# A third value buffer and another order of ScalarE's work in a dense layer's first chunk

**Trace summary.** How to read it: one execution, slowest core, us unless ns; L and a number is a source line. 1 busy time by engine, 2 the same in 40 slices (tenths; PEclk the granted TensorE clock), 3 DMA queues, 4 the chain that set the end, 5 groups by cost and what they waited for, 6 DMA issues and landing times. The chain is left out here.

```text
span 1401.0 us, 21357 instructions
## 1 busy us (share of the span) xinstructions
PE 1256.7 (90%) x6241; PEld 881.2 (63%) x6241; DVE 765.6 (55%) x2026; ACT 451.1 (32%) x889; POOL 493.8 (35%) x594
## 2 busy tenths in 40 slices
PE   5879998988899999969799979669999999999975
PEld 3555555656688888856455546447777777777743
DVE  6668877833534343356445535835555555555556
ACT  1215544545533333223234422712222222222210
POOL 7003332324200000020300000957777777777720
PEclk9969999999999999989899989879999999999988
DMA  7798665501000000016643202076677666643257
GB/s 273 224 209 130 98 94 77 85 10 43 18 1 0 1 0 1 1 38 240 194 120 100 73 1 90 19 221 216 200 211 215 202 191 205 211 130 84 49 157 263
DMA packets 107295, 164.51 MB, mean 117 GB/s; under 512 B 24295, under 2 KB 56923, under 8 KB 107200
## 3 DMA queue, kind: packets, MB, share of 16 engines
q1 hardware_dynamic: 89824, 122.49, 33.2%
q0 software_dynamic: 15264, 38.69, 9.6%
q10 hardware_dynamic: 2112, 2.10, 0.4%
HBM read 122.43 MB, written 48.69 MB: 122 GB/s over the span
## 5 line engine op out<-in xcount | busy, mean ns | idle before, releaser
L1788 PE MATMUL experts_ps_gu<-experts_wgu,experts_xt 128*128 x636 | 226.0, 478 | 2.2 <-ACT experts_xt L1834 2.2
L921 DVE TENSOR_REDUCE att_mx<-att_ps 128x1 f32<-128x512 f32 (+3 forms) x240 | 151.8, 652 | 89.1 <-PE att_ps L721 53.3
L721 PE MATMUL att_ps<-stacks_ks,stacks_qs 96*128 96x512 f32 (+4 forms) x384 | 156.7, 476 | 29.7 <-PEq L165 16.2
L1917 POOL DMA_INDIRECT y_parts<-experts_y,moe_target x159 | 163.1, 1026 | 56.7 <-issue 37.5
L1911 POOL DMA_INDIRECT experts_x<-x_rows,moe_source x159 | 155.1, 976 | 58.3 <-issue 47.4
L1834 ACT ACTIVATE experts_xt<-experts_ps_x 128x256 f32<-128x256 f32 x159 | 60.9, 383 | 332.4 <-PE experts_ps_x L1777 326.5
L857 ACT ACTIVATE att_pt<-att_ps 128x1024 f32<-128x1024 f32 (+3 forms) x160 | 121.7, 764 | 133.8 <-PE att_ps L743 133.3
L1808 PE MATMUL experts_ps_y<-experts_wd,experts_ht 96*128 x636 | 163.7, 379 | 0.9 <-DVE experts_ht L1865 0.9
L1788 PEld LDWEIGHTS experts_ps_gu<-experts_wgu,experts_xt 128*128 128x128 f32 x636 | 108.2, 190 | 68.4 <-issue 34.9
L1865 DVE COPY experts_ht<-experts_ps_h 96x256 f32<-96x256 f32 x159 | 66.9, 421 | 119.4 <-PE experts_ps_h L1798 119.2
L721 PEld LDWEIGHTS att_ps<-stacks_ks,stacks_qs 96*128 96x128 f32 (+1 forms) x384 | 80.1, 213 | 81.8 <-issue 43.3
(11 more groups left out here) (224 smaller groups left out, 2225.3 us busy)
## 6 DMA issues: line engine op xcount, KB each, us to landing
experts_wgu<-L_ffn_w_gate_up SPq DMA_DIRECT2D x64, 352.0 KB, 3.4
stacks_qs<-q_parts SPq DMA_DIRECT2D x112, 128.0 KB, 3.2
stacks_ks<-k_parts SPq DMA_DIRECT2D x112, 128.0 KB, 3.4
experts_wd<-L_ffn_w_down SPq DMA_DIRECT2D x64, 192.0 KB, 4.0
combine_got<-y_parts SPq DMA_DIRECT2D x24, 512.0 KB, 8.8
v<-stacks_values SPq DMA_DIRECT2D x4, 1024.0 KB, 6.6
stacks_vs<-v SPq DMA_DIRECT2D x16, 256.0 KB, 6.0
dense_words<-codes SPq DMA_DIRECT2D x3, 1024.0 KB, 10.7
```

Source lines behind the costliest of these rows:

```text
L721: ins = pe.matmul(out, qs[a][z][0:rows_a, h, i * P:(i + 1) * P], ks[a][z][0:rows_a, h, 0:width(i)], start=a == 0, stop=a == last_part and ...
L921: dve.tensor_reduce(mx[:, hs[0]:hs[-1] + 1, i], ps_1[:, (u.n * ng + g) % 2, 0:len(hs) * width(i)] .rearrange("p (h w) -> p h w", h=len(hs) ...
L1788: ins = pe.matmul(ps_gu[:, u.bank, 0:2 * FE], xt[:, u.bank, k, :], at_place(wgu, u, k), start=k == 0, stop=k == KD - 1)
L1917: pool.indirect_dma_start(out=parts_dram[:, :], out_offset=bass.IndirectOffsetOnAxis(ap=target[:, n:n + 1], axis=0), in_=y[n % L][:, :], i ...
```

**Old kernel.**

| what | value |
|---|---|
| median of three runs | 1403.08 us (1400.89 to 1506.06) |
| span of the profiled execution | 1401.0 us |
| TensorE busy (matmul) | 1256.7 us, 90% |
| VectorE busy | 765.6 us, 55% |
| ScalarE busy | 451.1 us, 32% |
| GpSimd busy | 493.8 us, 35% |
| 300 to 350 us: TensorE busy, granted clock | 40.58 us, 0.93 |
| 350 to 400 us | 44.24 us, 1.00 |
| 400 to 450 us | 50.00 us, 1.00 |

**Reference program.**

```python
x = x + _L0_attn_ref(_layernorm(x, axis=-1), ...)
x = x + _L0_ffn_ref(_layernorm(x, axis=-1), ...)
...
Wg = dequant_nvfp4(gate_W_packed, gate_scales)     # [2048, 256]: table value of each code times its block's scale
Wu = dequant_nvfp4(up_W_packed, up_scales)
Wd = dequant_nvfp4(down_W_packed, down_scales)     # [256, 2048]
gate = jnp.einsum('th,nh->tn', xt, Wg)
up = jnp.einsum('th,nh->tn', xt, Wu)
gelu = jnp.tanh(0.7978845608028654 * (gate + 0.044715 * gate ** 3)) * gate * 0.5 + gate * 0.5
inter = gelu * up
out = jnp.einsum('tn,hn->th', inter, Wd)
```

**Change tried.** There is a third value buffer, allocated once the attention's memory is free; pieces from number 4 on go through all three. Pieces 2 and 3 are converted (ScalarE) and multiplied by their scales (GpSimd) in the last body of the attention, ahead of ScalarE's other work in it. Piece 2's high and low parts are made ahead of step 0. Within a step of the first chunk ScalarE's order was conversion of the next piece, high part of the one before, activation, rounding; it is now activation, conversion, rounding, high part.

```diff
-VALUES = 2
+VALUES = 3
...
-        self.value = [s.sbuf(f"value{z}", [P, KD, PIECE]) for z in range(VALUES)]
+        self.value = [s.sbuf(f"value{z}", [P, KD, PIECE]) for z in range(VALUES - 1)]
...
+    def add_value(self, s):
+        self.value.append(s.sbuf(f"value{VALUES - 1}", [P, KD, PIECE]))
+    def place(self, n):
+        return n % (VALUES - 1) if n < SCALED_BESIDE_ATTENTION else (n - SCALED_BESIDE_ATTENTION + VALUES - 1) % VALUES
+    def emptied(self, n):
+        return n - VALUES + (2 if n < SCALED_BESIDE_ATTENTION else 1)
...
     def convert(self, act, n):
         w, part = n % KINDS, n // KINDS
         act.wait_ge(self.codes.packed, -(-(n + 1) * PIECE // PER_UNIT))
-        wait(act, self.low_done, n - VALUES + 1)
-        act.activation(self.value[n % VALUES][:, :, :],
+        wait(act, self.low_done, self.emptied(n))
+        act.activation(self.value[self.place(n)][:, :, :],
...
# attention, one body for each unit u, the last has u.n == UNITS + 1
+        def scaled_at_end(u):
+            return range(n_decoded, n_scaled) if u.n == UNITS + 1 else ()
...
                 if piece_at(u, 0) is not None:
                     decoder.multiply(pool, piece_at(u, 0))
+                for n in scaled_at_end(u):
+                    decoder.multiply(pool, n)
...
             def body(u):
                 v = u.plus(-1)
+                for n in scaled_at_end(u):
+                    decoder.convert(act, n)
                 exps(v, 0)
...
# dense layer
-        def decoding(c, m):
-            if c:
-                return []
-            return [n for n in ([n_decoded, n_decoded + 1] if m == 0 else [n_decoded + 1 + m]) if n < decoder.n]
+        def splitting(c, m):
+            n = n_decoded + 1 + m
+            return n if c == 0 and n < decoder.n else None
+        def converting(c, m):
+            n = n_scaled + m
+            return n if c == 0 and n < decoder.n else None
...
# VectorE
-                for piece in decoding(c, m):
-                    if piece > n_decoded:
-                        decoder.low(dve, piece - 1)
+                if splitting(c, m) is not None:
+                    decoder.low(dve, splitting(c, m))
             for k in range(KD):
                 low_part(0, k)
+            decoder.low(dve, n_decoded)
...
# ScalarE
                 n, q = c * NM + m, m % RING
-                for piece in decoding(c, m):
-                    decoder.convert(act, piece)
-                    if piece > n_decoded:
-                        decoder.high(act, piece - 1)
                 act.wait_ge(gate_done, n + 1)
                 wait(act, gated, n - 1)
                 act.activation(gs[:, n % 2, :], ps_gu[:, gate_bank(n), :], ACT.Gelu_apprx_tanh).then_inc(acted, 1)
+                if converting(c, m) is not None:
+                    decoder.convert(act, converting(c, m))
                 act.wait_ge(gated, n + 1)
                 act.activation(inner_high[:, q, :], inner[:, q, :], ACT.Copy).then_inc(inner_high_done, 1)
+                if splitting(c, m) is not None:
+                    decoder.high(act, splitting(c, m))
             for k in range(KD):
                 copy_xt(0, k)
+            decoder.high(act, n_decoded)
...
+SCALED_BESIDE_ATTENTION = BESIDE_ATTENTION + 2
```

More of the change, by code:

```diff
@@ L450, in multiply @@
     def multiply(self, pool, n):
-        value = self.value[n % VALUES][:, :, :]
+        value = self.value[self.place(n)][:, :, :]
         pool.wait_ge(self.scale_loaded[n % 2], 16 * (n // 2 + 1))
@@ L459, in high @@
         act.wait_ge(self.multiplied, n + 1)
-        act.activation(self.high_parts[n][:, :, :], self.value[n % VALUES][:, :, :], ACT.Copy)\
+        act.activation(self.high_parts[n][:, :, :], self.value[self.place(n)][:, :, :], ACT.Copy)\
             .then_inc(self.high_done, 1)
@@ L465, in low @@
         dve.wait_ge(self.high_done, n + 1)
-        dve.tensor_tensor(self.low_parts[n][:, :, :], self.value[n % VALUES][:, :, :],
+        dve.tensor_tensor(self.low_parts[n][:, :, :], self.value[self.place(n)][:, :, :],
                           self.high_parts[n][:, :, :].bitcast(F32), ALU.subtract).then_inc(self.low_done, 1)
@@ L547, in attention @@
 def attention(nc, tag, x_sb, ident, ident_bf, mask_q, stacks, pitch, causal, scale, normed,
-              codes=None, decoder=None, n_decoded=0):
+              codes=None, decoder=None, n_decoded=0, n_scaled=0):
     hu, hd, rows = stacks.hu, stacks.hd, stacks.rows
@@ L665, in body @@
                 if decoder:
-                    for n in range(n_decoded + 2):
+                    for n in range(n_scaled):
                         if u.n == (2 + n if n < 2 else 8 + 2 * n):
@@ L1007, with mlp @@
 NORM_AT = NM - 6
-def mlp(nc, tag, x_sb, ident, xn, decoder, n_decoded):
+def mlp(nc, tag, x_sb, ident, xn, decoder, n_decoded, n_scaled):
     turn_at = {NORM_AT + 1: 0, NORM_AT + 2: 1}
@@ L1057, in _ @@
         def _(sp):
-            for n in range(n_decoded + 2, decoder.n):
+            for n in range(n_scaled, decoder.n):
                 decoder.load(sp, n)
@@ L1062, in _ @@
         def _(pool):
-            for n in range(n_decoded, decoder.n):
+            for n in range(n_scaled, decoder.n):
                 decoder.multiply(pool, n)
@@ L1104, in _ @@
                     step(c, m)
-                    if c == 0 and m == decoder.n - n_decoded - 1:
-                        decoder.low(dve, decoder.n - 1)
                     if c and m == 0:
@@ L1139, in _ @@
                     step(c, m)
-                    if c == 0 and m == decoder.n - n_decoded - 1:
-                        decoder.high(act, decoder.n - 1)
                     if c + 1 < NCH:
@@ L2092, in program @@
                 attention(nc, "att0", x_sb, ident, ident_bf, mask_q, stacks, 32, True, (D // 16) ** -0.5,
-                          lambda b: None if b else xn, codes, decoder, BESIDE_ATTENTION)
+                          lambda b: None if b else xn, codes, decoder, BESIDE_ATTENTION, SCALED_BESIDE_ATTENTION)
             decoder.allocate(s0, decoder.n)
-            mlp(nc, "mlp", x_sb, ident, xn, decoder, BESIDE_ATTENTION)
+            decoder.add_value(s0)
+            mlp(nc, "mlp", x_sb, ident, xn, decoder, BESIDE_ATTENTION, SCALED_BESIDE_ATTENTION)
         nc.all_engine_barrier(sems_to_clear=range(first_sem, nc.free_semaphores[0]))
```

**After the run.** The edit saved 0.65% of the run time.

The changed kernel takes 1395.06 us (median of 7 runs, 1390.56 to 1400.58) against 1405.22 us for the kernel before in the same series (7 runs, 1400.89 to 1506.06). The ratio is 0.9935 with a 95% interval of 0.9914 to 0.9957, which is 9.1 us less (6.0 to 12.1). The one run of 1506.06 us was disturbed and is not in the ratio; without it the median of before is 1404.15 us.

A forecast was written before the change was run, and what follows sets the result against it. The prediction took a loop between ScalarE and VectorE, not TensorE, to bound the dense layer's first chunk. A gain of 13.9 us less 1.4 us in the tail gave net 12.5 us: likeliest 1390.5 us, range 1386 to 1397.

The forecast's parts named there:

- The ring: Dense layer's first chunk: conversion, high part, activation, product, rounding, low product, low part run serially, 5.5 us a step.
- TensorE's 4.21 us a step: First chunk: pace of later steps where VectorE waits for TensorE, claimed as the limit once the ring is cut.
- 13.9 us forecast: First chunk, step 0 to step 15: 77.1 us would become 15 x 4.21 = 63.2 us.
- the chunk's two extra transposes and the short first step about cancel: First chunk: extra transposes and a first step without down product were claimed to offset each other, so neither was counted.
- 1.4 us longer by the forecast: ScalarE's last attention body: conversions of 1.99 us ahead of the copy, against 0.55 us idle, make the tail later.
- The rival: Denser chunk costs clock behind it; with the tail the kernel is slower, about 1408 us; no chance of its own given.

**Why the prediction was right, and where its sum was off.**

**The main cause is the third value buffer.** Added alone to the kernel before, it gave a ratio of 0.9910 (0.9889 to 0.9932), which is all of the gain of the whole change (0.9935, 0.9914 to 0.9957). Taken out of the changed kernel, it left 0.9989 (0.9971 to 1.0007), no gain that can be told from none.

**The ring and its end.** The prediction held that the first chunk was bound by a ring, in which ScalarE's conversion of a piece waits for VectorE's low part two pieces back, and that without it TensorE's 4.21 us a step would bind. That is what happened: from step 0 to step 9 it took 37.2 us instead of 49.8 (eight steps of 5.83 us and one of 3.12), 4.13 a step, and TensorE waited for the other engines' data in that stretch for 0.5 us in all, where it had waited 8.0.

**Which part of the change does it.** The prediction gave the credit to the buffer and the new order together. The runs part them: with three buffers and ScalarE's old order the chunk takes 64.5 us, with two buffers and the new order 73.3, in the changed kernel 65.2, before 77.1. With two buffers the new order and the two pieces ahead gained 3.8 us in the chunk, and the whole kernel gained nothing that could be told from none. What the prediction did not see is why the ring stays closed there. The new order puts the conversion behind the activation, so GpSimd's scaling overlaps VectorE's low product. That product then took 2.5 us instead of 0.69, and the next conversion waited for the low part behind it. With two buffers and half of each scaling left out, the low product and the step both shrank by 1.1 us and the chunk took 65.0 us. In the changed kernel the same overlap makes the product 1.5 to 1.8 us long in eight steps, but no conversion waits for what follows, and it costs next to nothing.

**The size of the gain in the chunk: 13.9 us forecast, 11.9 measured.** The step that was off is "the chunk's two extra transposes and the short first step about cancel". They do not. Behind step 10 VectorE also normalizes the next chunk (371.17 to 376.13 us in the changed kernel), and TensorE waits 1.48 us for the normalized rows and then makes the two groups of transposes. The five steps from 10 to 15 take 23.8 us before and after, 2.7 more than 5 x 4.21. The ten steps ahead of them took 41.4, only 0.7 less than 42.1. The net is 2.0 us. The rows of the kernel before held this: 376.71 to 400.49 is 23.8 us for the five steps that the change does not touch.

**The tail, from the attention's last exponential to the dense layer's first copy: 1.4 us longer by the forecast, 2.9 measured.** The direct hold-up was right: the copy in the last attention body came 1.2 us later, as two conversions of 1.99 us together met 0.55 us of idle time. The sum lacks what this sets off: TensorE idled for 1.17 us more, and about 3 us later its granted clock fell to 0.76 and 0.67 in two stretches of 3 us, where it had been 1.00. Four products took 1.83 us instead of 1.13, and from the copy to the dense layer it took 1.7 us more. With the conversions placed behind the copy, where ScalarE had been idle for 2.97 us, the tail was 11.2 us again and the clock 1.00. So the clock is lost by the delay and not by anything that the two scalings on GpSimd do, since they ran there too. How much idle time the fall needs was not tried, and the loss has no fixed size: with two buffers and half of each scaling left out the tail took 14.9 us instead of 14.1.

**A term that was left out: 1.1 us back at step 0.** With pieces 2 and 3 converted and scaled in the last attention body (the lead), the first product no longer waits for ScalarE but for TensorE, 8.1 us behind the layer's first copy instead of 9.3. That holds while TensorE's clock rises soon: with two buffers and half of each scaling left out it stayed at 0.50 for 6 us there, and step 0 came at 9.2 us in spite of the lead. The lead as placed is still a net loss: 2.9 us for 1.1. Placed behind the copy, the lead costs nothing in the tail (11.2 us) and keeps step 0 at 8.2; the three stretches then took 84.5 us, against 85.9 with the buffer alone and 87.4 in the changed kernel. The timed ratios of the first two, 0.9917 and 0.9910, don't part them.

**The sum.** Forecast 13.9 - 1.4 = 12.5 us; by the traces 11.9 + 1.1 - 2.9 = 10.2 us, by the timed ratio 9.1 (6.0 to 12.1). The predicted 1390.5 us is 4.6 below the median of 1395.06, inside the range of 1386 to 1397, and "within 2%" was right. The rival, that a denser chunk costs clock behind it, did not come about: the layer's other three chunks take 207.54 us before and after.

The new order alone, without the buffer and without the two pieces ahead, was not run, so how much it would give stays open.

**What to carry to other kernels.**

Find the ring before choosing the cure: list for one step which wait closes it, and ask which single change opens it. Here one more buffer opened it. The reordering and the head start were not needed, and the head start as it was placed cost 2.9 us in another stage. When work is moved to fill an engine's idle time, put it behind the instruction that others wait for in that stretch and not ahead of it, even if the idle time seems to begin there. When a target pace is taken from a steady stretch, subtract it from a stretch with the same side work, or take the side work's cost from the rows as a term of its own.

**What the runs showed of the hardware.**

**VectorE and GpSimd hold each other up.** A VectorE product of two SBUF tiles (0.69 us alone) that starts during GpSimd's 2.4 us scaling ends about 0.5 us behind it, and shows as a longer instruction (1.5 to 2.5 us), not as idle time. A longer one (1.22 us alone) that started 0.13 us after a scaling took 3.43. A VectorE product with one operand in PSUM keeps its 0.69 us even when it starts in the middle of a scaling. If VectorE's product of two SBUF tiles starts first, GpSimd's scaling grows from 2.38 to 3.02 us instead. The Trainium skill says this in its page "SBUF — State Buffer", section "Who interferes with whom": a VectorE instruction with two SBUF inputs contends with a GpSimd instruction that reads SBUF, one with at most one SBUF input (outside the modes that use two ports) does not, and issue order decides who blocks. The traces of this case agree in all three points: 1.79 us for 0.69, 0.69 for 0.69, and 3.02 for 2.38 when VectorE was first.

**A wait of 1.2 us can cost more than itself.** With ScalarE's copy 1.2 us late, TensorE had the same work as before, and the other 1.7 of the tail's 2.9 us came with a clock that stood at 1.2 GHz for part of the 6 us from 311 to 317 us, about 3 us behind the wait. TensorE had been busy for 1.76 of the 3 us ahead of the fall, and none of its waits for data in the tail so far was longer than the added 1.17 us. In one stretch of the kernel before (305 to 308 us) it was busy for only 1.54 of 3 us and the clock stayed at 1.00, so what exactly made it fall stays open.
